# Issuing input loads from SyncE instead of ScalarE, and splitting a tile assignment over two phases of VectorE

### Which function is being tuned?

```python
def _L0_gnn_ref(x, adjacency_matrix, W, b, alpha):
    deg = adjacency_matrix.sum(axis=-1)
    deg = jnp.where(deg != 0, deg, 1.0)
    d_inv_sqrt = deg ** (-0.5)
    norm_adj = d_inv_sqrt[:, :, None] * adjacency_matrix * d_inv_sqrt[:, None, :]
    a_plus = norm_adj + jnp.maximum(alpha[0], 1e-10) * jnp.eye(N)
    h = jnp.einsum('bnm,bmf->bnf', a_plus, x)
    return jnp.einsum('bnf,pf->bnp', h, W) + b

def _L0_ffn_ref(x, gamma, beta, Wr, br, W1, b1, W2, b2):
    ...                                    # xn: layer norm of x
    logits = jnp.einsum('bsd,de->bse', xn, Wr) + br
    top_vals, top_idx = jax.lax.top_k(logits, 2)
    w = jax.nn.softmax(top_vals, axis=-1)
    ...                                    # w_full: w at top_idx, 0 elsewhere
    for e in range(8):
        h = gelu(einsum(xn, W1[e]) + b1[e])
        y = y + (einsum(h, W2[e]) + b2[e]) * w_full[..., e, None]
    return y

x = x + _L0_gnn_ref(_layernorm(x), adj, ...)
x = x + _L0_ffn_ref(_layernorm(x), ...)
```

### What was edited?

The loads of x and adj for steps 3 to 15 are issued by SyncE instead of ScalarE, with the same waits; their place in SyncE's stream is ahead of the fetches of phase k % 4 == 0. `assign` is cut in two: `count_tiles` (up to the running sums) stays in phase k % 4 == 3, the rest moves to phase k % 4 == 0, behind `scale_inputs` (the last step keeps both together). `stats`, the bn_stats of x, moves from phases 0 and 1 of a step to phases 1 and 3, and stands ahead of `weigh` (the logits) in phase 1.

```diff
@@ block.sync
             def load(s):
+                p = s % NL
                 for k in range(2):
+                    if s >= NL:
+                        q = N * (s - NL) + (N // 2) * (k + 1)
+                        sp.wait_ge(xb_ready, q)
+                        sp.wait_ge(tr_ps, q)
+                        sp.wait_ge(deg_ready, 2 * (s - NL) + k + 1)
...
             load(2)
             sp.dma_start(W2_sb[:, :].rearrange("p (e c f) -> p e c f", e=E, c=C),
                          W2.rearrange("e (c p) f -> p e c f", p=P)).then_inc(w2_loaded, 16)
+            load(3)
...
+                if k % N == 0 and k >= N and k // N + 3 < S:
+                    load(k // N + 3)
                 s = (k - 8) // N
                 if k % N == 0 and FIRST <= s < S - 1:
                     for d in full_of(s):
@@ block.scalar
-            def load(s):
...
-                if k % N == 1 and k // N + 3 < S:
-                    load(k // N + 3)
@@ block.vector
-            def assign(n, m):
+            def count_tiles(n):
...
                     nc.vector.tensor_tensor(sums[:, 1 - a, LEAD:], sums[:, a, LEAD:], sums[:, a, LEAD - (1 << i):LEAD + L - (1 << i)],
                                             ALU.add).then_inc(sums_ready, 1)
+
+            def assign(n, m):
+
                 until = sums[:, 1, LEAD:]
...
-                if k % N == 1 and k >= 5:
-                    weigh((k - 5) // N)
                 if k % N == 2 and k >= 6:
                     choose((k - 6) // N)
                 if k % N == 3 and k >= 7:
                     s = (k - 7) // N
                     rows(s)
                     if FIRST <= s:
+                        count_tiles(s - FIRST)
+                    if s == S - 1:
                         assign(s - FIRST, len(full_of(s)))
-                if k % N < 2 and k >= N and k // N + 2 < S:
-                    stats(k // N + 2, k % N)
+                s = (k - 8) // N
+                if k % N == 0 and FIRST <= s < S - 1:
+                    assign(s - FIRST, len(full_of(s)))
+                if k % N % 2 == 1 and k >= N and k // N + 2 < S:
+                    stats(k // N + 2, k % N // 2)
+                if k % N == 1 and k >= 5:
+                    weigh((k - 5) // N)
```

More of the change, by code:

```diff
@@ L306, in load @@
             def load(s):
+                p = s % NL
                 for k in range(2):
+                    if s >= NL:
[3 more added lines that the diff above has]
+                        sp.wait_ge(deg_ready, 2 * (s - NL) + k + 1)
                     g = slice(HT * k, HT * (k + 1))
-                    sp.dma_start(xt[:, s % NL, g], x_v[s][:, g]).then_inc(x_loaded[s % NL][k], 16)
-                    sp.dma_start(at[:, s % NL, g], adj_v[s][:, g]).then_inc(adj_loaded[s % NL][k], 16)
+                    sp.dma_start(xt[:, p, g], x_v[s][:, g]).then_inc(x_loaded[p][k], 16)
+                    sp.dma_start(at[:, p, g], adj_v[s][:, g]).then_inc(adj_loaded[p][k], 16)
             def numbers(source, most):
```

### What does the profiler show before the change?

The page is one execution under the profiler, slowest core; times in us unless marked ns, Lnnn a source line. Parts: engine busy times, 40 slices in busy tenths (PEclk is TensorE's granted clock), DMA queues, the critical chain, the costliest instruction groups (busy, mean ns, idle before and its releaser), DMA issues. The chain is left out here.

```text
span 579.5 us, 16018 instructions
## 1 busy us (share of the span) xinstructions
PE 483.7 (83%) x3834; PEld 454.1 (78%) x3834; DVE 378.7 (65%) x1912; ACT 386.8 (67%) x1635; POOL 362.0 (62%) x379
## 2 busy tenths in 40 slices
PE   5686567658798889899998998988788999999990
PEld 5455456548798879889997997987787999999980
DVE  2567777877889778898877988675443444444430
ACT  2576666657697858797796886765355666666660
POOL 0613877756688776778787887767763444444441
PEclk9777887789999979999998999999799999999996
DMA  7809333367989898798999587797998789878500
GB/s 216 235 11 227 114 113 109 96 193 228 303 277 313 264 310 272 247 278 266 321 283 319 168 293 228 245 294 240 311 276 244 214 244 272 256 221 235 159 7 7
DMA packets 113061, 129.08 MB, mean 223 GB/s; under 512 B 15730, under 2 KB 75537, under 8 KB 112968
## 3 DMA queue, kind: packets, MB, share of 16 engines
q1 hardware_dynamic: 75664, 96.67, 56.6%
q10 hardware_dynamic: 28216, 13.79, 8.7%
q0 software_dynamic: 9088, 17.60, 8.5%
HBM read 105.97 MB, written 23.84 MB: 224 GB/s over the span
## 5 line engine op out<-in xcount | busy, mean ns | idle before, releaser
L437 POOL DMA_INDIRECT out_dram<-o,xj x156 | 154.5, 990 | 103.0 <-DVE o L887 74.4
L608 ACT ACTIVATE h<-H,wj 128x128 f32<-128x128 f32 x512 | 146.3, 373 | 48.8 <-PE H L1056 47.1
L429 POOL DMA_INDIRECT pair_lists<-x1e,row_no x128 | 125.8, 983 | 64.3 <-issue 31.6
L1056 PE MATMUL H<-xjT,wj 128*128 128x128 f32 x1024 | 139.8, 281 | 0.0
L1078 PE MATMUL Y<-wj,h 128*128 128x128 f32 x1024 | 139.7, 281 | 0.0
L1078 PEld LDWEIGHTS Y<-wj,h 128*128 128x128 f32 x1024 | 128.9, 198 | 0.7
L1056 PEld LDWEIGHTS H<-xjT,wj 128*128 128x128 f32 x1024 | 128.7, 197 | 0.1
L884 DVE SCALAR_TENSOR_TENSOR o_part<-Y,xj 128x128 f32<-128x128 f32 x156 | 54.4, 349 | 107.7 <-PE Y L1078 92.0
L574 ACT ACTIVATE squares<-x1e 128x128 f32<-128x128 f32 x128 | 50.7, 405 | 43.3 <-DVE x1e L738 36.8
L1016 PE MATMUL UB<-V,xT 128*128 128x146 f32 x256 | 49.1, 318 | 24.2 <-ACT xT L539 23.5
L615 ACT ACTIVATE xjT<-X 128x128 f32<-128x128 f32 x156 | 43.9, 281 | 35.8 <-PE X L1065 15.7
(11 more groups left out here) (148 smaller groups left out, 764.1 us busy)
## 6 DMA issues: line engine op xcount, KB each, us to landing
wj<-w_table SPq DMA_DIRECT2D x256, 289.0 KB
xj<-pair_lists SPq DMA_DIRECT2D x156, 70.0 KB
xt<-in_x_dram ACTq DMA_DIRECT2D x26, 256.0 KB, 5.4
at<-in_adj_dram ACTq DMA_DIRECT2D x26, 256.0 KB, 5.9
out_dram<-o,xj POOLq DMA_INDIRECT x156
pair_lists<-x1e,row_no POOLq DMA_INDIRECT x128
pair_lists<-pad_rows SPq DMA_DIRECT2D x29, 70.0 KB, 3.1
xt<-in_x_dram SPq DMA_DIRECT2D x6, 256.0 KB, 6.4
```

The costliest lines, as they stand in the source:

```text
L429: nc.gpsimd.indirect_dma_start(out=lists[:, :], out_offset=bass.IndirectOffsetOnAxis(ap=row_no[:, p, t:t + 1], axis=0), in_=x1e[:, p, t, : ...
L437: nc.gpsimd.indirect_dma_start(out=out_rows, out_offset=bass.IndirectOffsetOnAxis(ap=xj[:, j % NX, TOK:TOK + 1].bitcast(U32), axis=0), in_ ...
L608: last = nc.scalar.activation(h[:, j % 2, i, c, :], H[j % 2][:, n * P:(n + 1) * P], ACT.Gelu, bias=b1_of(j, i, c))
L1056: last = nc.tensor.matmul(H[j % 2][:, n * P:(n + 1) * P], w1_of(j, i, c), xjT[:, j % 2, :], start=True, stop=True)
```

### What were the times without the change?

| what | value |
| --- | --- |
| median of 3 runs | 578.26 us (576.61 to 578.6) |
| the profiled execution: its time, its span | 581.23 us, 579.5 us |
| TensorE matmul busy | 483.7 us (83%) |
| VectorE busy | 378.7 us (65%) |
| ScalarE busy | 386.8 us (67%) |
| GpSimd busy | 362.0 us (62%) |
| mean granted clock of TensorE | 0.926 |
| moved by DMA | 129.08 MB, mean 223 GB/s |

### Faster or slower?

Run time went down by 2.5%.

| | before | after |
| --- | --- | --- |
| median | 578.43 us (576.61 to 582.66, 4 runs) | 565.93 us (561.68 to 566.2, 4 runs) |
| ratio, with its 95% interval | | 0.9747 (0.97 to 0.9794) |
| profiled execution, its span | 581.23 us, 579.5 us | 566.2 us, 564.5 us |
| TensorE matmul busy | 483.7 us | 486.2 us |
| VectorE busy | 378.7 us | 376.7 us |

The account below looks back on a forecast made before the run. The prediction took a ring of ScalarE, TensorE and VectorE to bound the kernel until the last 65 job slots. From 578.3 us it took 13 (loads) and 3 (VectorE), added 4 (fetches): about 566 us, range 556 to 576 us.

Parts of the forecast that it names:

- Every phase is a ring through ScalarE, TensorE and VectorE: Until the last 65 job slots, the three engines run in program order and any one's stall soon reaches TensorE.
- The first term: ScalarE computes nothing while issuing four load transfers a step; moving thirteen such loads to SyncE gains 13 us.
- The second term: VectorE's phase 3 gets 0.5 us shorter, eleven times, so TensorE waits less for job outputs; counted as 3 us gained.
- The third term: Loads ahead of the row fetches in SyncE's stream delay rows for VectorE: 0.3 us a step, 4 us lost.
- the chances: For the whole kernel: faster by over 0.5% 0.82, within 0.5% 0.10, slower 0.08.

### Why the total was right and its terms were not

**The main cause.** The larger part of the gain is VectorE's new order, and of that above all the cut of the tile assignment. (A step is 8 graphs in four phases; steps are told apart here by the moment at which VectorE computes their row numbers. Nine steps are those from step 5 to step 14.) With VectorE's order alone the kernel took 0.9835 of the time before, with the loads alone 0.991; between steps 3 and 15, where jobs run beside the convolution, the first took 292.5 us and the second 300.0 us, against 300.1 us before. The mechanism is a ring of engines: row numbers on VectorE, eight indirect scatters on GpSimd, fetches by SyncE, the fetched rows on VectorE, the next row numbers. GpSimd has hardly any room in it: with the unexplained gaps ahead of its scatters it was occupied for 220.6 of 235.4 us in nine steps before the change. It also computes a norm power between the fourth and the fifth scatter, from ScalarE's variances, and these need the residual that stands on VectorE behind the whole assignment of 3.1 us. So what the assignment holds up there can end in a wait of GpSimd. Its wait for the variances was 5.7 us in nine steps before and 1.0 us after. With the scatters moved ahead of the norm power and the assignment left whole, steps 3 to 15 of the kernel with the loads alone fell from 300.0 to 292.8 us, about what the change to VectorE gave; with one more power of 1.7 us on GpSimd in each of eleven steps the kernel after grew there from 291.5 to 303.6 us. That shows the ring and GpSimd's place in it. TensorE's wait for a job's output fell from 15.1 to 12.7 us in nine steps; it also fell, from 20.1 to 15.0 us, when only the scatters were moved, so at least in part it follows the ring. That it adds nothing of its own was not shown.

**"Every phase is a ring through ScalarE, TensorE and VectorE"** was the step behind the other errors. The prediction left GpSimd out, though beyond its work and the gaps ahead of its scatters it stood idle for only 14.8 of 235.4 us in nine steps before the change.

**The first term, the loads at 13 us,** was too large: nine stalls beside jobs at 0.8 us and four before them at 1.5 us. The sign was right. The early idle time of 4.72 us on ScalarE, which the profile put down to VectorE, was rightly read as the issues of the loads: four starts fill it, from 45.12 to 50.01 us. In the kernel after, 0.37 us are left there, and 1.74 us one phase later. With the loads alone the row numbers of step 0 came 2.7 us earlier, and over all kernels they came at 57.6 to 60.3 us where ScalarE issued transfers there and at 53.4 to 54.9 us where it didn't. Removing the stalls beside jobs brought nothing that shows: steps 3 to 15 took 300.0 us with the loads alone and 300.1 us before. TensorE's waits behind the loads, 6.8 us in nine steps, did go away with the loads alone, but its waits for the output of a job grew from 15.1 to 20.1 us. It got its 0.9 us in the phase of the load, 6.23 to 5.33 us on average from the first matmuls of one phase's convolution to those of the next, and gave it back in the other phases: phase 0 took 7.94 us instead of 7.27 us, phase 3 took 6.57 us instead of 6.29 us. Put back into the kernel after as 32-byte transfers, the stalls left the time from step 0 to step 15 where it was, 336.1 and 336.3 us.

**The second term, VectorE at 3 us,** was a third of what was measured, 1.65% or some 9.5 us. The prediction counted how long VectorE is busy in phase 3, which shrinks by 0.5 us a step, and not what the moved piece stands in front of: 1.4 us of assignment left the way of the residual of phase 0, and in its place came statistics. With the loads moved, the assignment cut and the statistics kept in their old places, steps 3 to 15 took 289.3 us, in one execution, so the cut alone gives what the full change gives there (291.5 us) or more. The move of the statistics has its gain elsewhere: about 2.8 us between steps 0 and 3 (47.5 to 44.7 us). In the total the two can't be told apart.

**The third term, 4 us for fetches held back by the loads in SyncE's stream,** named a cost that isn't there. VectorE's waits for rows did grow (7.8 to 12.9 us in nine steps with the loads alone), but the first fetch of a step came no later after the row numbers: 18.6 us, 19.1 us before. And SyncE, with the loads in its stream, still waited 38.0 us in those nine steps for scattered rows to land, in every step before its first fetch (58.7 us before). So the rows weren't later, and VectorE came to them earlier. The Trainium skill, DMA: Bandwidth & Descriptors, section "Issuing engines are not separate DMA queues", says that transfers started by different engines run on the same 16 DMA engines and interleave, and that another issuing engine saves only the time of issuing. The trace agrees: the median time to landing of the x and adj loads was 5.4 and 5.9 us from ScalarE in the kernel before, 5.8 and 6.0 us from SyncE with the loads alone and 5.4 and 5.7 us in the kernel after, and four starts took about 2 us of ScalarE.

**The sum.** The loads, with the cost on SyncE taken off, were put at 9 us and gave 0.9%, some 5 us; VectorE was put at 3 us and gave some 9.5 us. The errors cancelled, so it is luck that 565.93 us met the forecast of 566 us. The range and the chances held for reasons that were partly wrong.

### What carries over to other kernels?

When several engines run in program order, list for each of them, in the stretch in question, its busy time and its issue gaps together, and take the one without room as the pace; here it was GpSimd, with a busy share of only 62% over the whole kernel before, the lowest of the four compute engines. A piece of work is worth what stands behind it on the way to that engine: 1.4 us taken from in front of a residual was worth more than 2 us of stall in a stream with slack. And a wait that grows after a change may only be the place where the time won in front of it ends up: look at when the awaited thing happens against a fixed mark before blaming a queue.

### What did the runs show of the hardware?

An indirect scatter of 128 rows held GpSimd for 0.96 us, with an idle gap of 0.30 us ahead of most of them, in which the profile shows nothing awaited: nearly a third more than its busy time says. In nine steps these gaps came to some 39 us. The starts of four transfers of 512 pieces each held ScalarE for about 2 us whether the pieces had 512 or 32 bytes (idle times of 2.25 and 1.81 us). Four such starts took SyncE from 0.39 to 0.94 us each in the kernel after:

```profile
278.79 0.39 SPq L315 DMA_DIRECT2D xt<-in_x_dram  x1
279.22 0.59 SPq L316 DMA_DIRECT2D at<-in_adj_dram  x1
279.92 0.94 SPq L315 DMA_DIRECT2D xt<-in_x_dram  x1
280.91 0.80 SPq L316 DMA_DIRECT2D at<-in_adj_dram  x1
```

What stays open: with VectorE's order alone the row numbers of step 0 came 1.3 us later than before (58.9 us), with the loads alone 2.7 us earlier, and with both 4.2 us earlier, more than the two parts' sum. These are single executions, and no run tells whether that is more than their spread.
